# Transformer block on eight cores: rows of maxima sent one by one, and a feed-forward that blends from PSUM

**Trace summary.** How to read it: one execution, slowest core, us unless ns; L and a number is a source line. 1 busy time by engine, 2 the same in 40 slices (tenths; PEclk the granted TensorE clock), 3 DMA queues, 4 the chain that set the end, 5 groups by cost and what they waited for, 6 DMA issues and landing times. The chain is left out here.

```text
span 591.0 us, 21640 instructions; the slowest of 8 cores (580.5 to 591.0 us)
## 1 busy us (share of the span) xinstructions
PE 499.5 (85%) x9242; PEld 311.7 (53%) x9242; DVE 407.6 (69%) x1606; ACT 290.3 (49%) x519; POOL 159.0 (27%) x238
## 2 busy tenths in 40 slices
PE   2799867899998999999999997879896288878596
PEld 1466613344455465564555553656664187757474
DVE  3773597889996999999668851274365578852751
ACT  1343302545575677686887676122353044545332
POOL 1443410122020241222412776333354000000243
PEclk9899957989998999999999999598999589998799
DMA  8359984775447000000000000000047540000001
GB/s 220 115 126 150 129 83 134 139 178 130 104 121 210 3 5 3 5 3 3 5 3 4 5 6 3 1 1 1 6 110 220 143 131 17 7 8 3 1 18 72
DMA packets 36290, 38.79 MB, mean 66 GB/s; under 512 B 11854, under 2 KB 30782, under 8 KB 36066
## 3 DMA queue, kind: packets, MB, share of 16 engines
q1 hardware_dynamic: 34892, 37.20, 27.8%
q0 software_dynamic: 1152, 0.17, 0.2%
q10 hardware_dynamic: 150, 0.03, 0.0%
HBM read 23.05 MB, written 7.34 MB: 51 GB/s over the span
## 5 line engine op out<-in xcount | busy, mean ns | idle before, releaser
L990 ACT ACTIVATE full_probs<-full_pS 128x464 f32<-128x464 f32 (+6 forms) x304 | 177.8, 629 | 109.6 <-PE full_pS L91 107.7
L1009 DVE TENSOR_REDUCE full_maxes<-full_pM 116x1 f32<-116x444 f32 (+7 forms) x261 | 143.6, 589 | 15.3 <-PE full_pM L91 13.8
L91 PE MATMUL full_pM<-full_k_local,full_q_local 117*32 117x401 bf16 (+19 forms) x1408 | 116.5, 333 | 3.0 <-DVE full_maxes L1018 1.1
L91 PE MATMUL full_pS<-full_q_local,full_k_local 120*32 120x232 bf16 (+5 forms) x1920 | 101.4, 282 | 4.9 <-issue 2.4
L940 PE MATMUL full_pO<-full_probs,v_far 128*17 128x232 f32 (+6 forms) x1216 | 99.1, 399 | 0.2
L1018 DVE CUSTOM_DVE_ANT_0 masked<-full_pM,mask_wide 116x380 bf16<-116x380 f32 (+9 forms) x160 | 83.0, 527 | 14.1 <-issue 12.8
L91 PEld LDWEIGHTS full_pS<-full_q_local,full_k_local 120*32 120x32 bf16 (+1 forms) x1920 | 46.1, 96 | 41.5 <-ACT full_probs L990 22.1
L1398 ACT ACTIVATE band_probs<-band_pS 128x1024 f32<-128x1024 f32 (+2 forms) x40 | 37.3, 942 | 59.6 <-PE band_pS L104 56.8
L91 PEld LDWEIGHTS full_pM<-full_k_local,full_q_local 117*32 117x32 bf16 (+1 forms) x1408 | 37.2, 94 | 47.1 <-DVE full_maxes L1009 21.5
L1409 DVE CUSTOM_DVE_ANT_0 band_masked<-band_pM,mask_q 128x160 bf16<-128x160 f32 (+1 forms) x138 | 36.4, 314 | 16.6 <-issue 15.8
L940 PEld LDWEIGHTS full_pO<-full_probs,v_far 128*17 128x17 f32 (+2 forms) x1216 | 32.0, 98 | 9.7 <-issue 2.0
(11 more groups left out here) (204 smaller groups left out, 864.7 us busy)
## 6 DMA issues: line engine op xcount, KB each, us to landing
full_k_local<-k_parts SPq DMA_DIRECT2D x12, 200.5 KB
full_k_local<-k_parts SPq DMA_DIRECT2D x6, 401.0 KB
proj_a_xt<-in_L_attn_a_x SPq DMA_DIRECT2D x4, 512.0 KB, 10.1
full_q_local<-q_parts SPq DMA_DIRECT2D x24, 72.5 KB
full_q_local<-q_parts SPq DMA_DIRECT2D x12, 145.0 KB
band_q_op<-q_parts SPq DMA_DIRECT2D x12, 145.0 KB, 2.9
band_k_op<-k_parts SPq DMA_DIRECT2D x12, 145.0 KB, 2.8
band_q_op<-proj_b_parts SPq DMA_DIRECT2D x12, 116.0 KB, 2.9
```

Of the source, the lines that this page charges most:

```text
L91: mm = pe.matmul(out[first:end], stationary[:, first:end], moving, start=start, stop=stop)
L990: act.activation(probs[0:rows, u % 2, 2 * pair:2 * pair + 2, unit.lo:unit.width], pS[0:rows, pair, :, unit.lo:unit.width], ACT.Exp).then_i ...
L1009: dve.reduce_max(out, bank[0:QW, 0:p.width], AX.X).then_inc(ring_read, 1)
```

**Old kernel.**

| what | value |
|---|---|
| median of 3 runs | 593.47 us |
| fastest run | 590.55 us |
| profiled execution, its own time | 592.78 us |
| profiled execution, span of the slowest core (core 0) | 591.0 us |
| spans of the eight cores | 580.5 to 591.0 us |
| busy: TensorE, VectorE, ScalarE, GpSimd | 499.5, 407.6, 290.3, 159.0 us |
| mix_a, first transposes to last product (timeline) | 368.1 to 423.8 us |
| band attention, first scores to last normalisation (timeline) | 472.8 to 552.8 us |
| mix_b, first residual sum to last sum (chain and timeline) | 545.0 to 588.5 us |

**Task.**

```python
def _L0_ffn_ref(x, W_r, W_k, W_v, mu_r, mu_k):
    x_prev = jnp.concatenate([jnp.zeros((B, 1, C), x.dtype), x[:, :-1, :]], axis=1)
    xr = mu_r * x + (1.0 - mu_r) * x_prev
    xk = mu_k * x + (1.0 - mu_k) * x_prev
    r = jax.nn.sigmoid(jnp.einsum('btc,dc->btd', xr, W_r))
    k = jnp.einsum('btc,dc->btd', xk, W_k)
    k_act = jnp.square(jax.nn.relu(k))
    return r * jnp.einsum('btc,dc->btd', k_act, W_v)

# x: (4, 2048, 256) float32; attn_a: 16 heads, causal, ALiBi bias; attn_b: band of 64 keys to each side
x = x + attn_a(_layernorm(x))
x = x + _L0_ffn_ref(_layernorm(x), ...)
x = x + attn_b(_layernorm(x))
x = x + _L0_ffn_ref(_layernorm(x), ...)
```

**Patch.** It has two parts.

- In both attentions, store_max issues the store of each of the three rows as soon as the split has written that part, where it waited for the whole split before. Who issues stays: GpSimd in the full attention, ScalarE's queue for the first group of the band and SyncE for the others. In the full attention VectorE makes the splits of the first and the last four turns and GpSimd those of the others, ahead of its own store.
- In the feed-forward, GpSimd's difference of neighbouring tokens (step) and ScalarE's plain copy of the transposed rows (xnT) go. ScalarE writes two copies of the transposed rows scaled by 1 - mu, one for each blend, and VectorE makes the blend from the transposed rows in PSUM (mu times them, plus the scaled copy of the preceding token). In mix_a the statistics of chunk c + 2 come behind the gate multiplication of chunk c. In mix_b the residual sums move from GpSimd to VectorE, and the last pair of tiles is multiplied, added and stored in two halves that lie in different PSUM banks.

```diff
@@ -846,8 +846,8 @@
 
             def store_max(n):
                 s, g = TURNS[n]
-                pool.wait_ge(split_step, SPLIT_STEPS * (n + 1))
-                for part in range(3):
+                for part, steps in enumerate((1, 3, SPLIT_STEPS)):
+                    pool.wait_ge(split_step, SPLIT_STEPS * n + steps)
                     row = FULL_ROWS - 3 + part
                     at = slice(row, row + 1)
                     seg = q_extra[at, 0] if s == EXTRA else q_local[at, s]
@@ -1219,8 +1219,8 @@
             return min(WINDOW, KPAD - t * P)
 
         def store_max(eng, g):
-            eng.wait_ge(split_step, 4 * g + 4)
-            for s in range(3):
+            for s, steps in enumerate((1, 2, 4)):
+                eng.wait_ge(split_step, 4 * g + steps)
                 row = BAND_ROWS - 3 + s
                 eng.dma_start(q_op[row:row + 1, g * HG:(g + 1) * HG].rearrange("r h (t q) -> r (h t) q", q=P),
                               max_parts[:, s]).then_inc(max_loaded, 16)
@@ -1503,14 +1503,14 @@
     eps = sb("eps", [QW, NJ], early)
     rstd = sb("rstd", [QW, QT], early)
     xn = sb("xn", [QW, 2, NJ, C], early)
-    step = sb("step", [P, CH, BANK], early)
+    mu_rest = sb("mu_rest", [P, 2, CH], early)
+    relu = sb("relu", [P, CH, BANK], early)
     if wo_sb is not None:
         oT = sb("oT", [P, CH, BANK])
 
-    xnT = sb("xnT", [P, CH, 1 + L])
+    before = sb("before", [P, 2, CH, 1 + L])
     xk = sb("xk", [P, 2, CH, BANK])
     xr = sb("xr", [P, 2, CH, BANK])
-    relu = sb("relu", [P, CH, BANK])
     act_k = sb("act_k", [P, CH, BANK])
     gate = sb("gate", [QW, 2, 2, C])
     prod = sb("prod", [QW, 2, 2, C])
@@ -1520,6 +1520,8 @@
     pK = pA if wo_sb is None else pV
     pR = psum("pR", [P, 2, 2, C])
 
+
+    last_value = [pV[0:QW, chunks[-1].tiles // 2 - 1, 0], pT[0:QW, 0, 0:C]]
     const_set = sem("const_set")
     oT_ready = sem("oT_ready")
     oT_done = sem("oT_done")
...
@@ -1557,13 +1561,17 @@
 
     def sync(sp):
         if out_rows is not None:
-            for r, (c, n, tile) in enumerate(pairs):
+            for r, (c, n, tile) in enumerate(pairs[:-1]):
                 sp.wait_ge(x2_done, r + 1)
                 sp.dma_start(out_rows[:, tile:tile + 2], x_tiles[:, tile:tile + 2]).then_inc(x_stored, 16)
-            sp.wait_ge(x_stored, 16 * len(pairs))
+            for a in range(2):
+                sp.wait_ge(x2_done, len(pairs) + a)
+                sp.dma_start(out_rows[:, QT - 2 + a], x_tiles[:, QT - 2 + a]).then_inc(x_stored, 16)
+            sp.wait_ge(x_stored, 16 * (len(pairs) + 1))
 
     def pool(pool, after):
         pool.memset(eps[:], EPS)
+        pool.tensor_scalar(mu_rest[:], mu[:], -1.0, 1.0, ALU.mult, ALU.add)
         pool.memset(power[:], -0.5).then_inc(const_set, 1)
         pool.wait_ge(const_set, 1)
 
@@ -1574,14 +1582,6 @@
             pool.wait_ge(vareps_done, c + 1)
             pool.tensor_tensor(rstd[:, at], vareps[:, at], power[:, 0:n], ALU.pow).then_inc(rstd_done, 1)
 
-        def differ(c):
-            first, cols = chunks[c].start, size(chunks[c])
-
-            wait_past(pool, blend_done, 2 * c)
-            pool.wait_ge(xnT_done, 2 * c + 2)
-            pool.tensor_tensor(step[:, :, 0:cols], xnT[:, :, first + 1:first + 1 + cols],
-                               xnT[:, :, first:first + cols], ALU.subtract).then_inc(step_done, 1)
-
         if v_next is not None:
             fill_values(pool, v_next)
 
@@ -1589,24 +1589,21 @@
             pool.memset(v_next[:, BT - 1, :, 0:D], 0.0)
         norm(0)
 
-        pool.wait_ge(xnT_done, 2)
-        pool.memset(xnT[:, :, 0:1], 0.0).then_inc(const_set, 1)
-        pool.wait_ge(const_set, 2)
-        differ(0)
+        pool.wait_ge(before_done, 1)
+        pool.memset(before[:, :, :, 0:1], 0.0).then_inc(const_set, 1)
         norm(1)
         for c in range(NC):
-            if c + 1 < NC:
-                differ(c + 1)
             if c + 2 < NC:
                 norm(c + 2)
-            for r in of_chunk[c]:
-                _, n, tile = pairs[r]
-                pool.wait_ge(prod_done, r + 1)
-                pool.tensor_tensor(x_tiles[0:QW, tile:tile + 2], x1[:, tile:tile + 2], prod[:, n], ALU.add
-                                   ).then_inc(x2_done, 1)
+            if wo_sb is not None:
+                for r in of_chunk[c]:
+                    _, n, tile = pairs[r]
+                    pool.wait_ge(prod_done, r + 1)
+                    pool.tensor_tensor(x_tiles[0:QW, tile:tile + 2], x1[:, tile:tile + 2], prod[:, n], ALU.add
+                                       ).then_inc(x2_done, 1)
             after(c)
 
-    def residual(dve, c):
+    def add_heads(dve, c):
         for r in of_chunk[c]:
             _, n, tile = pairs[r]
             if wo_sb is not None:
@@ -1614,6 +1611,8 @@
             op = dve.tensor_tensor(x1[:, tile:tile + 2], x_tiles[0:QW, tile:tile + 2],
                                    o_rows[0:QW, tile:tile + 2] if wo_sb is None else pA[0:QW, n], ALU.add)
         op.then_inc(x1_done, 1)
+
+    def statistics(dve, c):
         dve.wait_ge(x1_done, c + 1)
         at = tiles_of(c)
         for j in range(at.start, at.stop):
@@ -1625,6 +1624,10 @@
             op = dve.bn_aggr(meanvar[:, j], stats[:, j])
         op.then_inc(aggr_done, 1)
 
+    def residual(dve, c):
+        add_heads(dve, c)
+        statistics(dve, c)
+
     def normal(dve, c):
         dve.wait_ge(rstd_done, c + 1)
 
@@ -1640,7 +1643,6 @@
 
         def blend(c):
             first, cols = chunks[c].start, size(chunks[c])
-            dve.wait_ge(step_done, c + 1)
             for n, dst in enumerate((xk, xr)):
 
                 if n == 0:
@@ -1648,19 +1650,39 @@
                 elif c >= 2:
                     dve.wait_ge(r_ready, pairs_before(c - 1))
                 for h in range(CH):
+                    dve.wait_ge(before_done, 4 * c + (4 if n == 1 else 3 if h == 1 else 1))
+                    if c == 0:
+                        dve.wait_ge(const_set, 2)
                     op = dve.scalar_tensor_tensor(
-                        out=dst[:, c % 2, h, 0:cols], in0=step[:, h, 0:cols], scalar=mu[:, n, h:h + 1],
-                        in1=xnT[:, h, first:first + cols], op0=ALU.mult, op1=ALU.add)
+                        out=dst[:, c % 2, h, 0:cols], in0=pT[:, h, 0:cols], scalar=mu[:, n, h:h + 1],
+                        in1=before[:, n, h, first:first + cols], op0=ALU.mult, op1=ALU.add)
+                    if n == 0 and h == 0:
+                        op.then_inc(lower_blended, 1)
                 op.then_inc(blend_done, 1)
 
         def multiply(c):
             for r in of_chunk[c]:
-                n = pairs[r][1]
+                _, n, tile = pairs[r]
                 dve.wait_ge(gate_done, r + 1)
+                if wo_sb is None and r == len(pairs) - 1:
+                    multiply_last(n, tile)
+                    return
                 dve.wait_ge(mv_ready, r + 1)
 
                 wait_past(dve, x2_done, pairs_before(c))
                 dve.tensor_tensor(prod[:, n], gate[:, n], pV[0:QW, n], ALU.mult).then_inc(prod_done, 1)
+                if wo_sb is None:
+                    dve.wait_ge(prod_done, r + 1)
+                    dve.tensor_tensor(x_tiles[0:QW, tile:tile + 2], x1[:, tile:tile + 2], prod[:, n], ALU.add
+                                      ).then_inc(x2_done, 1)
+
+        def multiply_last(n, tile):
+            for a in range(2):
+                dve.wait_ge(*((tile_ready, 1) if a == 0 else (mv_ready, len(pairs))))
+                dve.tensor_tensor(prod[:, n, a], gate[:, n, a], last_value[a], ALU.mult).then_inc(prod_done, 1)
+                dve.wait_ge(prod_done, len(pairs) + a)
+                dve.tensor_tensor(x_tiles[0:QW, tile + a], x1[:, tile + a], prod[:, n, a], ALU.add
+                                  ).then_inc(x2_done, 1)
 
         if not begun:
             residual(dve, 0)
@@ -1677,9 +1699,10 @@
             if wo_sb is None and more:
                 normal(dve, c + 2)
             if wo_sb is not None and more:
-                residual(dve, c + 2)
+                add_heads(dve, c + 2)
             multiply(c)
             if wo_sb is not None and more:
+                statistics(dve, c + 2)
                 normal(dve, c + 2)
             after(c)
 
@@ -1696,17 +1719,24 @@
                 act.activation(oT[:, h, 0:cols], pA[:, h].rearrange("p a c -> p (a c)")[:, 0:cols], ACT.Copy
                                ).then_inc(oT_done, 1)
 
-        def copy_xnT(c):
+        def copy_before(c):
+
+
+
+
             first, cols = chunks[c].start, size(chunks[c])
-            for h in range(CH):
+            for n, h in ((0, 0), (0, 1), (1, 1), (1, 0)):
                 act.wait_ge(xT_ready, 2 * c + h + 1)
-                act.activation(xnT[:, h, 1 + first:1 + first + cols], pT[:, h, 0:cols], ACT.Copy
-                               ).then_inc(xnT_done, 1)
+                if (n, h) == (1, 0):
```

(24 more changed lines are left out.)

**Effect.** Run time went down by 1.0%.

| what | before | after |
|---|---|---|
| median | 592.99 us (4 runs) | 584.63 us (4 runs) |
| ratio, 95% interval | | 0.9895 [0.9847, 0.9944] |
| profiled execution, its own time | 592.78 us | 583.83 us |
| its spans over the cores | 580.5 to 591.0 us | 573.2 to 581.9 us |

A forecast was written before the change was run, and what follows sets the result against it. TensorE was taken to bound the feed-forward and to wait for stores in the band, with VectorE's maxima close behind. Terms 3 + 1 + 0.8 + 0.8 + 1.2 + 0.2 = 7 us took 593.5 to 586.5 us, range 582 to 591.5.

The forecast's parts named there:

- the first feed-forward: First feed-forward, where TensorE bounds: 1 us saved by the statistics order, two extra ScalarE copies costing perhaps 0.2 us; 0.8 us counted.
- the band's third row is issued sooner: Band stores: the first two issues overlap the split's later steps, so the third starts about 1.1 us earlier.
- The band's term: Band stage: four groups would give 4.4 us; VectorE's maxima run close behind TensorE, so 3 us counted.
- The clock: Shorter TensorE waits keep its clock up; three or four recoveries would bring 580 us; chance 0.10 for over 2% faster.
- The product that was named: First feed-forward's middle key product: 5.05 us after a 1.96 us wait, against 3.38 us in the last feed-forward.
- the statistics behind the multiplication: First feed-forward, middle key product: of TensorE's 1.96 us idle about 0.9 us stays, 1 us saved.
- GpSimd's 1.7 us difference: Feed-forward blend: its removal wins nothing, as VectorE is busy with statistics until then at the first chunk.
- The last feed-forward: Middle key product's 0.82 us wait for the blend goes (0.8 us), plus 1.2 us at the end and 0.2 us store.
- The tail: End of the last feed-forward: 0.69 us product and 1.26 us GpSimd addition become about 0.8 us in VectorE halves.
- The smaller last store: End of the last feed-forward: a smaller last store may give 0.2 us more.
- The full attention: Full attention's early stores: only VectorE's splits overlap the issues; its three waits hold 4.8 us, 1 us counted.

**Why the prediction was right, and which steps were not.**

The forecast was 586.5 us, within 2% and 1.2% faster; measured were 584.63 us and 1.05%. The direction and the sum held. The parts of the sum did not all hold: the band gave its share in other places than was thought, the first feed-forward lost where a gain was counted, and these errors cancel in part. That the sum came so close is partly luck.

**Main cause, forecast rightly: the band's third row is issued sooner.** The band attention takes its heads in four groups. For each, VectorE splits the row maxima into three rows, one queue stores them, and TensorE waits for all three stores ahead of the group's scores; each issue holds its queue for 0.72 us. Issued behind the whole split, the third starts 1.8 us after the split's last operation starts in the last two groups; issued row by row, 0.6 to 0.8 us after it. The kernel before with only this edit in the band took 0.9945 [0.9902, 0.9988] of its time, and its band attention was 4.3 us shorter in the median core (8.3 + 78.0 us became 7.2 + 74.8 us). With the stores of both attentions the ratio was 0.9922 [0.9872, 0.9972]; with the feed-forward changes alone it was 1.0017 [0.9972, 1.0063]. So the stores carry the gain.

**The band's term was mis-sized, 3 us forecast and 4.3 to 4.5 us measured, and composed in another way.** The prediction counted 1.1 us for each of the four groups and took off a third, as VectorE's maxima run close behind TensorE. Over 32 cores of four kernels with the band's stores behind the whole split (late) and 32 of four kernels with them row by row (early), the first group gave 1.1 us. The two middle groups gave nothing (52.5 and 52.3 us from the first exponential to the last split): TensorE's waits for their stores mostly went, and other waits took their place. The last group gave 3.6 us (26.0 and 22.4 us from its split to the band's end), and 3.7 us between the kernel before and the kernel after (26.1 and 22.4 us). There the 3.7 us are three things. The third issue starts 1.1 us sooner. The scores start 2.1 us behind that issue in place of 3.4 us, 1.3 us sooner. And the work from the scores to the band's end takes 18.5 us in place of 19.8 us, 1.3 us less, by the clock. The last two had no term in the sum.

**The landing.** Before, a 16 KB instruction fetch started ahead of the third row's packets in all eight cores and ran into them, and the last packet came 2.1 to 2.8 us after the first row's first; after, all rows of the last group were through ahead of the fetch, in 1.6 to 1.7 us, and TensorE's wait there fell from 3.00 to 3.36 us to 0.64 to 0.98 us. Adding 90 TensorE instructions ahead of the band moved the fetch onto the second row: the 80th of the 120 packets then came at 1.1 to 1.7 us, in place of 0.9 to 1.0 us in six of the eight cores. So the fetch holds packets of a data store back. The third group of the changed kernel shows it once more: in two cores (5 and 7) the fetch met the third row there, the last packet came at 2.9 and 3.1 us, and TensorE waited 1.6 and 2.1 us where the others waited 0.3 us or not at all. The run with the added instructions shortened the last group's wait by only 0.5 us, since the fetch still lay on the stores, so that the fetch makes up the whole 1.3 us of later landing is argued and not shown. The Trainium skill ("Runtime: NRT & Kernel Launch", Instruction fetch mechanics) says that an engine's sequencer refills its instructions in blocks of 16 KiB through a DMA queue of its own, and calls the cost mostly hidden. The trace agrees on the size (73 packets, 1.20 MB) and shows a cost outside the fetching engine: a store that another engine waits for.

**The clock was named as the way to a larger gain; it gave one in the band, and not at the product that was named.** Behind the last group's wait of 2.4 to 3.5 us, 28 of 32 cores with the late stores ran part of the next work at 1.2 GHz (in core 0 of the kernel before: granted clock 1.00 through 3.28 us of waiting, 0.67 over the next 5.1 us). Behind 0.3 to 1.0 us, none of 32 cores with the early stores did. From the start of these scores to the band's end a core of the kernel before with the low clock took 19.8 to 20.6 us, the one without it 18.4 us, and those of the kernel after 18.4 to 18.7 us.

The product that was named is the first feed-forward's middle key product. With a wait of 1.96 us ahead of it (1.90 to 2.20 us over the cores) it took 5.05 us in place of 3.35 us in 27 of 40 cores of the five kernels with the old feed-forward; the granted clock was 1.00 through the wait and 0.67 over the product. With 0.94 us it took 3.35 us in all 14 cores of the two kernels with the new order (two more, whose mean granted clock was 0.90, are left out), and with 1.57 us in all 8 cores with the old order and the new blend. But behind the new 2.0 us wait, 6 of those 14 cores lost about 1.7 us in the work that follows.

**The step that failed: the statistics behind the multiplication, forecast as 1 us saved in the first feed-forward.** VectorE computed the last chunk's statistics ahead of the first chunk's gate multiplication, which the middle key product waits for; the change puts them behind it. It cut TensorE's wait ahead of the middle key product from 1.96 to 0.94 us, as forecast. But the same statistics feed the normalisation of the last chunk, whose transposes come next on TensorE, and these now wait 2.0 us where they waited for nothing. The prediction followed the delayed operations to no consumer. With the old order put back in the changed kernel, a core whose clock stayed at 2.4 GHz from early in the output projection on took 48.4 us from there to the next projection, in place of 50.0 us: the new order costs 1.6 us. Against the kernel before (48.7 us) the change as a whole is 1.3 us longer there. With the losses by the clock, from the first key product to the next projection, the part averaged 36.9 us as it was (standard error 0.2 us), 37.8 us as changed (0.3 us), and 35.1 us in all eight cores with the old order and the new blend. So the first feed-forward, forecast at 0.8 us of gain, lost about 1 us. The other part of the blend did help there: without GpSimd's 1.7 us difference the wait with the old order was 1.57 us and not 1.96, and no core lost the clock. The device time does not separate the two orders: 0.9914 [0.9882, 0.9946] with the old one, 0.9895 [0.9847, 0.9944] with the new one.

**The last feed-forward: 2.2 us forecast, 1.6 to 1.7 us measured** (38.5 us became 36.8 us, and 36.9 us without the early stores). The wait of 0.82 us ahead of its middle key product is gone. The tail was put at 0.8 us instead of 0.69 + 1.26 us, 1.2 us saved, and gave 0.8 us: VectorE's operations on the last tiles queue behind each other, so the very last product starts 0.4 us later behind its matmul than before. The smaller last store gave 0.3 us, with 0.2 forecast.

**The full attention, 1 us forecast, stays open.** With its early stores alone the ratio was 1.002 [0.9972, 1.0068]. The traces of kernels with and without them differ by 1.8 us in the mean core (290.0 and 291.8 us, standard error 0.5 us each).

Added up from the measured parts: 4.5 us from the band, 1.7 us from the last feed-forward, about 1 us lost in the first and 0 to 2 us gained in the full attention make 5.2 to 7.2 us, beside 6.2 us by the ratio. The forecast of 7 us had the loss as a gain and the band too small.

**What to carry to other kernels.**

When a wait is for the last of several small stores that one queue issues in turn, issue each as its data is ready. What counts is when the last issue starts. Here three issues of 0.72 us take longer than the split, so the last one came sooner by as much as the first one did (1.1 us). Such a wait is worth most where nothing can take its place (here in the first and the last group), and more than its length where the clock falls behind it. When an operation is moved behind another to end a wait, follow what the moved one feeds to its next consumer on the engine that sets the pace: here a 1.0 us shorter wait was paid for with a 2.0 us one. Compare parts by the median over cores and group cores by clock, as the slowest core of one execution mixes effects of several us.

**What the runs showed of the hardware.**

- A 16 KB instruction fetch (0.9 to 1.5 us long) delays packets of a data store that are due beside it: in the last group the last of 120 packets came at 1.9 to 2.9 us in place of 1.6 to 1.7 us, and in the third group of two cores of the changed kernel at 2.9 and 3.1 us. In the band's second and third group of the kernel before, a fetch lay beside the stores too (start 0.06 to 0.89 us after the first packet), and the last packet still came at 1.63 to 1.78 us. So not every meeting costs; which of them do was not tried.
- A wait of TensorE can cost more than its length, and waits of nearly the same length did not cost every core the same. Behind 2.4 to 3.5 us, 28 of 32 cores ran part of the next work at 1.2 GHz; behind 1.90 to 2.20 us, 27 of 40; behind 2.0 us after other work, 6 of 14; behind 0.94 and 1.57 us, none of 22; behind 0.3 to 1.0 us in the band, none of 32.
- The first feed-forward has several lengths in one kernel (50.7, 53.4 and 55.5 us before, from the transposes ahead of the output projection): 1.7 us lie in the middle key product, the rest in or ahead of the first key product, where the clock is low for some 4 to 13 us. Two executions of eight cores can differ by 3 us in their medians with the same code: 55.5 us in the kernel before, and 52.0 us in the one with the band's stores alone, whose feed-forward is the same.
